# A fused differential-attention block: unrolled bodies, projection and output steps in four 128x32-tiled pieces, maxima steps over three key blocks

### What does this kernel compute?

```python
mod = (silu(c) @ wmod).reshape(4, 6, 1, -1)
sa, ca, ga, sb, cb, gb = (mod[:, i] for i in range(6))   # ga, gb kept away from 0 by 0.25
h = layernorm(x) * (1 + ca) + sa
q, k, v = h @ Wq.T, h @ Wk.T, h @ Wv.T
aw = softmax(q k^T * 8**-0.5)                            # per query/key head, 2048 x 2048
aw = aw[:, :, 0] - lam * aw[:, :, 1]
attn = aw @ v
attn = rmsnorm(attn) * subln_w * (1 - LAMBDA_INIT)
x = x + ga * (attn @ Wo.T)
h = layernorm(x) * (1 + cb) + sb
x = x + gb * (h @ (ternary(weight) * scale).T)
```

### What was edited?

Every loop over batches and bodies is written out, so the conditions on them are decided while the program is built; only the branch on the exact-maxima flag stays. A step is cut into four pieces, placed after the weighted sums of four units in a row (units 3 to 6 and 11 to 14 of a segment; 7 to 10 for the first step), and each 128x128 matmul of a step becomes four matmuls with 32 stationary columns each; transposes become matmuls with the identity as moving data. A maxima step takes three key blocks, and there are 11 of them in place of 13. The ring of PSUM slots runs on across bodies. Waits whose only purpose was to stand alone ahead of a register value are plain waits.

```diff
-    STEP_UNITS = [NB * (n // 2) + (9, 13)[n % 2] for n in range(A_STEPS + E_STEPS)]
-    M_STEPS = 8 + 1 + NC
-
-    M_GROUPS = {3: [0, 1, 2], 4: [3, 4, 5], 5: [6, 7, 8], 6: [9, 10]}
-
-    M_UNITS = {NB * s + 10 + (2 * k if s == 6 else k): i for s, steps in M_GROUPS.items() for k, i in enumerate(steps)}
-    M_UNITS |= {NB * 6 + 15: 11, NB * 7 + 9: 12}
+    PIECES = 4
+
+
+    STEP_PIECES = {NB * (n // 2) + ((7 if n == 0 else 3), 11)[n % 2] + p: (n, p)
+                   for n in range(A_STEPS + E_STEPS) for p in range(PIECES)}
+    M_BLOCKS = 3
+    M_BOUNDS = -(-NB // M_BLOCKS)
+    M_STEPS = M_BOUNDS + 1 + NC
+
+
+    M_UNITS = {NB * 3 + 8: 0, NB * 3 + 9: 1, NB * 3 + 10: 2, NB * 4 + 8: 3, NB * 4 + 9: 4, NB * 4 + 10: 5,
+               NB * 5 + 8: 6, NB * 5 + 9: 7, NB * 6 + 8: 8, NB * 6 + 10: 9, NB * 7 + 3: 10}
     S_LINKS, E_LINKS, P_LINKS = 7, 6, 4
...
-        def slot_of(n):
-
-
-            assert 2 * BODY % SLOTS == 1
-            return n % SLOTS if n < 2 * BODY - 1 else 1
+        def slot_of(body, n):
+            return (body * 2 * BODY + n) % SLOTS
+
+        def aux_before(b, gp, u, steps, outputs, maxima):
+
+            last = None
+            for v in range(u):
+                n, p = STEP_PIECES.get(v, (None, None))
+                if p == PIECES - 1 and (steps if n < A_STEPS else outputs):
+                    last = ("a", n) if n < A_STEPS else ("e", n - A_STEPS)
+                if maxima and v in M_UNITS:
+                    last = ("m", M_UNITS[v])
+            return last
...
-            with loop(nc, act, B * GP) as body:
+            for body in range(B * GP):
                 for n in range(2 * BODY):
                     u = n // PAIRS
                     act.wait_ge(scores_ready, body * (2 * BODY) + n + 1)
                     if n % PAIRS == 0:
                         act.wait_ge(pv_done, body * BODY + u + 1)
-                    nc.scalar.activation(probs[:, u % PRING, n % PAIRS, :, :], slots[slot_of(n)], ACT.Exp).then_inc(exp_done, 1)
+                    nc.scalar.activation(probs[:, u % PRING, n % PAIRS, :, :], slots[slot_of(body, n)], ACT.Exp).then_inc(exp_done, 1)
...
-            def transposes(src, c, bank):
-                for n in range(BPC):
-                    last = nc.tensor.transpose(bank[:, n * P:(n + 1) * P], src[:, n, c * P:(c + 1) * P], ident[:, :])
+            def transposed(src, c, n, bank):
+                for j in range(0, P, 32):
+                    last = nc.tensor.matmul(bank[j:j + 32, n * P:(n + 1) * P], src[:, n, c * P + j:c * P + j + 32], ident[:, :], start=True, stop=True)
                 return last
 
-            def token_products(hT, w, n0, bank):
-
-                for n in range(n0, n0 + 2):
-                    for c in range(EC):
-                        last = nc.tensor.matmul(bank[:, (n - n0) * E:(n - n0 + 1) * E], hT[:, c, n * P:(n + 1) * P], w[:, c, :],
-                                                start=(c == 0), stop=(c == EC - 1))
+            def token_product(hT, w, n, c, bank):
+
+                for j in range(0, P, 32):
+                    last = nc.tensor.matmul(bank[j:j + 32, (n % 2) * E:(n % 2 + 1) * E], hT[:, c, n * P + j:n * P + j + 32], w[:, c, :],
+                                            start=(c == 0), stop=(c == EC - 1))
                 return last
 
-            def a_step(job, i, ahead=False):
-
-                bank = ps[:, i, :] if ahead else aux
-                if i == 0:
-                    pe.wait_ge(a_normed, job + 1)
-                elif i == 2 or not ahead:
-
-                    pe.wait_ge(a_evacuated, job * A_STEPS + i)
+            def feature_product(w, f, hT, half, c, bank):
+
+                t = slice(half * (CH // 2), (half + 1) * (CH // 2))
+                for j in range(0, P, 32):
+                    last = nc.tensor.matmul(bank[j:j + 32, t], w[:, c, f * P + j:f * P + j + 32], hT[:, c, t], start=(c == 0), stop=(c == EC - 1))
+                return last
+
+            def a_piece(i, p, bank):
+
                 if i < 2:
-                    last = transposes(normed, i, bank)
-                elif i < 6:
-                    w = (wq, wk)[(i - 2) // 2]
-                    f = (i - 2) % 2
-                    for c in range(EC):
-                        last = nc.tensor.matmul(bank, w[:, c, f * P:(f + 1) * P], a_hT[:, c, :], start=(c == 0), stop=(c == EC - 1))
-                else:
-                    last = token_products(a_hT, wv, (i - 6) * 2, bank)
-                last.then_inc(a_product, 1)
-
-            def e_step(job, i, bank=aux, place=None):
+                    return transposed(normed, i, p, bank)
+                if i < 6:
+                    return feature_product((wq, wk)[(i - 2) // 2], (i - 2) % 2, a_hT, p // 2, p % 2, bank)
+                return token_product(a_hT, wv, (i - 6) * 2 + p // 2, p % 2, bank)
+
+            def e_piece(i, p, bank):
+
+                if i < 2:
+                    return token_product(e_attn, wo, i * 2 + p // 2, p % 2, bank)
+                if i < 4:
+                    return transposed(normed, i - 2, p, bank)
+                return token_product(e_hT, wf, (i - 4) * 2 + p // 2, p % 2, bank)
...
-                if i < 8:
-                    for blk in (2 * i, 2 * i + 1):
+                if i < M_BOUNDS:
+                    for blk in range(M_BLOCKS * i, min(M_BLOCKS * (i + 1), NB)):
                         for c in range(EC):
-                            at = (blk % 2) * (NS * BOX) + c * (NS // EC) * BOX
+                            at = (blk % M_BLOCKS) * (NS * BOX) + c * (NS // EC) * BOX
                             for sign in range(2):
                                 last = nc.tensor.matmul(bank[:, at:at + (NS // EC) * BOX], q_sign[:, c, sign, blk * P:(blk + 1) * P],
                                                         box_w[:, c, sign, :, :].rearrange("p h k -> p (h k)"), start=(sign == 0), stop=(sign == 1))
-                elif i == 8:
+                elif i == M_BOUNDS:
                     pe.wait_ge(m_crit_done, m + 1)
                     last = nc.tensor.transpose(aux[0:1, 0:P], m_crit[:, 0:1], ident[:, :])
                 else:
-                    last = m_transposes(i - 9)
+                    last = m_transposes(i - M_BOUNDS - 1)
...
-                pe.wait_ge(exp_done, body * (2 * BODY) + n + 1 + (n in (1, 2 * BODY - 1)))
+                pe.wait_ge(exp_done, body * (2 * BODY) + n + 1)
                 for half in range(2):
                     at = 64 * half
-                    last = nc.tensor.matmul(slots[slot_of(n)][:, half, :], keys[buf][at:at + KS_ROWS, n % PAIRS, blk * P:(blk + 1) * P],
+                    last = nc.tensor.matmul(slots[slot_of(body, n)][:, half, :], keys[buf][at:at + KS_ROWS, n % PAIRS, blk * P:(blk + 1) * P],
...
-            with loop(nc, pe, B) as b:
-                wait_alone(pe, m_flag_set, b + 1, pe_passed)
+            for b in range(B):
+                pe.wait_ge(m_flag_set, b + 1)
                 exact = pe.value_load(m_flag[0:1, 0:1], min_val=0, max_val=1)
+                pe.reg_mov(behind, 1)
                 with pe.If(exact > 0):
 
-                    with pe.If(b > 0):
...
-                with loop(nc, pe, GP) as gp:
+                for gp in range(GP):
                     body = b * GP + gp
-                    ejob = (body + (B - 1) * GP) % (B * GP)
+                    steps, outputs, maxima = b < B - 1, b > 0, b < B - 1 and gp == GP - 1
                     for u in range(BODY):
                         if u % UNITS == 0:
                             buf = u // UNITS
@@ -758,40 +752,56 @@
                             scores(body, u, n)
                         if u >= LAG:
                             weighted(body, u - LAG)
-                        else:
+                        elif gp > 0:
+                            weighted(body - 1, BODY - LAG + u)
+                        elif b > 0:
                             with pe.If(pe.snap(behind, min_val=0, max_val=1) > 0):
                                 weighted(body - 1, BODY - LAG + u)
-                        if u in M_UNITS:
+                        before = aux_before(b, gp, u, steps, outputs, maxima)
+                        if maxima and u in M_UNITS:
                             i = M_UNITS[u]
-                            with pe.If(b < B - 1):
-                                with pe.If(gp == GP - 1):
-
-                                    if i > 0:
-                                        pe.wait_ge(m_evacuated, (b + 1) * M_STEPS + i)
-                                    if i in (0, 3):
-                                        pe.wait_ge(a_evacuated, (body + NC) * A_STEPS + (7 if i == 0 else 8))
-                                    if i in (3, 6, 9, 11):
-                                        with pe.If(b > 0):
-                                            pe.wait_ge(e_evacuated, ejob * E_STEPS + {3: 1, 6: 3, 9: 5, 11: 6}[i])
-                                    m_step(b + 1, i)
```

(140 more changed lines are left out.)

215 lines of the change are left out of this document (94 added, 121 removed).

### What does the profiler show before the change?

One profiled execution on the slowest core, in us unless ns is written; L12 is line 12 of the kernel. 1 busy time (PEld: TensorE's weight loads), 2 busy tenths in 40 slices (PEclk: granted clock), 3 DMA queues, 4 the chain that ended last, 5 costly groups with the idle time before them and its releaser, 6 DMA issues.

```text
span 4187.6 us, 80093 instructions
## 1 busy us (share of the span) xinstructions
PE 3831.9 (92%) x26194; PEld 933.0 (22%) x26194; DVE 1214.3 (29%) x2854; ACT 3794.8 (91%) x4132; POOL 629.7 (15%) x401
## 2 busy tenths in 40 slices
PE   5699999999899999999989999999998999999996
PEld 2121212222122222222212222222221212222123
DVE  7322213223222222223332222222331212212124
ACT  1599999999889999999989999999999999999992
POOL 4111212111020111202012120111201011000100
PEclk8799999999999999999999999999999999999998
DMA  3302112110131313112130121313012120301201
GB/s 123 78 28 36 42 29 37 37 33 25 33 51 34 52 33 46 36 34 49 33 52 28 35 48 34 52 34 52 28 33 37 25 39 10 43 14 29 34 13 60
DMA packets 112536, 164.09 MB, mean 39 GB/s; under 512 B 18821, under 2 KB 86661, under 8 KB 111881
## 3 DMA queue, kind: packets, MB, share of 16 engines
q1 hardware_dynamic: 112072, 158.19, 20.3%
HBM read 97.82 MB, written 60.32 MB: 38 GB/s over the span
## 4 chain that ended last, share of the span: by engine, by line
issue 52%; ACT 31%; PE 10%; POOL 2%; DVE 2%; ACTq 2%; DMA 0%; POOLq 0%; DVEq 0%; SPq 0%
ACT probs L583 31%; PE ps L701 3%; PE ps L628 3%; PE ps L688 2%; PE ps L610 2%; POOL seg_rs L556 2%; ACTq L580 2%; DVE a_qk L901 0%; DVE normed L816 0%; DVE c_exp L829 0%; DMA m_scr<-wmod_sb 0%; PE ps L592 0%; POOL e_rstd L533 0%; DVE box L885 0%; DVE a_qabs L882 0%
## 5 line engine op out<-in xcount | busy, mean ns | idle before, releaser
L583 ACT ACTIVATE probs<-ps 128x1024 f32<-128x1024 f32 x4096 | 3773.5, 1269 | 217.1 <-PE ps L688 216.1
L701 PE MATMUL ps<-probs,values 128*32 128x512 f32 x16384 | 2188.6, 606 | 7.5 <-DVE seg_t L944 7.1
L688 PE MATMUL ps<-queries,keys 64*128 64x512 bf16 x8192 | 1519.9, 387 | 238.6 <-issue 30.2
L688 PEld LDWEIGHTS ps<-queries,keys 64*128 64x128 bf16 x8192 | 367.6, 93 | 2334.0 <-ACT probs L583 2251.0
L556 POOL TENSOR_TENSOR seg_rs<-seg_ms,neg_half 64x16 f32<-64x16 f32 x128 | 370.2, 2892 | 2675.7 <-DVE seg_ms L953 2675.7
L944 DVE STREAM_TRANSPOSE seg_t<-ps 128x512 f32<-128x512 f32 x128 | 91.8, 717 | 1225.9 <-PE ps L701 1224.7
L701 PEld LDWEIGHTS ps<-probs,values 128*32 128x32 f32 x16384 | 322.9, 108 | 557.7 <-issue 495.6
L955 DVE TENSOR_TENSOR seg_n<-seg_d,seg_rs 64x256 f32<-64x256 f32 x128 | 53.4, 418 | 384.6 <-POOL seg_rs L556 384.6
L927 DVE TENSOR_TENSOR e_tmp<-ps,e_gate 128x512 f32<-128x512 f32 x64 | 44.2, 690 | 351.7 <-PE ps L610 350.3
L901 DVE TENSOR_SCALAR a_qk<-ps 128x512 f32<-128x512 f32 x64 | 44.2, 691 | 339.8 <-PE ps L628 336.6
L959 DVE SCALAR_TENSOR_TENSOR seg_a<-seg_n,subln_sb 32x256 f32<-32x256 f32 x256 | 105.8, 413 | 6.0
(11 more groups left out here) (119 smaller groups left out, 1259.9 us busy)
## 6 DMA issues: line engine op xcount, KB each, us to landing
queries<-q_scr SPq DMA_DIRECT2D x384, 64.0 KB
keys<-k_scr SPq DMA_DIRECT2D x384, 64.0 KB
v_scr<-a_v SPq DMA_DIRECT2D x128, 128.0 KB, 1.9
values<-v_scr SPq DMA_DIRECT2D x32, 512.0 KB
q_scr<-a_parts SPq DMA_DIRECT2D x32, 384.0 KB, 2.5
k_scr<-a_parts SPq DMA_DIRECT2D x32, 384.0 KB, 2.5
a_x<-in_x_dram SPq DMA_DIRECT2D x16, 512.0 KB, 4.0
attn_scr<-seg_o SPq DMA_DIRECT2D x128, 64.0 KB, 1.6
```

Source lines behind the costliest of these rows:

```text
L583: nc.scalar.activation(probs[:, u % PRING, n % PAIRS, :, :], slots[slot_of(n)], ACT.Exp).then_inc(exp_done, 1)
L688: last = nc.tensor.matmul(slots[slot_of(n)][:, half, :], keys[buf][at:at + KS_ROWS, n % PAIRS, blk * P:(blk + 1) * P], queries[buf][at:at ...
L701: last = nc.tensor.matmul(pv[j:j + VW, :], values[buf][:, blk, half, :], probs[:, u % PRING, pair, half, :], start=(blk == 0), stop=(blk = ...
```

### How long did it take before?

| | |
|---|---|
| median of 3 runs | 4190.92 us (4188.63 to 4191.21) |
| the profiled execution | 4189.34 us, its span 4187.6 us |
| TensorE matmul busy | 3831.9 us (92%) |
| ScalarE busy | 3794.8 us (91%) |
| VectorE busy | 1214.3 us (29%) |
| exponentials, 4096 | 3773.5 us, idle before them 217.1 us, of which 216.1 us until a scores matmul ended |
| weighted sums, 16384 matmul records | 2188.6 us |
| scores, 8192 matmul records | 1519.9 us |
| mean granted TensorE clock | 0.98 |

### What happened to the run time?

The edit saved 3.4% of the run time.

The changed kernel takes 4045.54 us (median of 4, 4043.37 to 4052.62) against 4191.01 us; the ratio is 0.9657, 95% interval 0.964 to 0.9674.

A forecast was written before the change was run, and what follows sets the result against it. ScalarE's exponentials were taken to set the pace in the bodies. Removing 108 us of idle time at steps, giving back 43 us and gaining 15 us from loops made -80 us, so about 4111 us, between 4065 and 4150.

The forecast's parts named there:

- That ScalarE bounds the bodies and idles 1.06 us at each of 120 steps: In the sixteen bodies: ScalarE sets the pace and idles 1.06 us per projection or output step, 127 of 217 us.
- The cost of a piece and the sum of debts: At the 120 steps: 0.48 us a piece, largest debt 1.02 against 0.86 us absorbed, 0.16 us idle left; removes 108 us.
- What the loops cost: At batch boundaries and the start: loops and register branches gone should take perhaps 15 us off.
- The first step at unit 7: First transposing step, moved from unit 9: TensorE waits 3.4 us for normalized rows, 2.5 us idle in nine bodies, 22 us.
- the two batch starts: Where batches start: the earlier first transposing step makes two starts 3.7 us longer each, 7 us given back.
- The maxima steps: Between the pieces: denser maxima blocks add about 8 us.
- The second output step: Its evacuation, one unit later and ahead of the segment's transpose on VectorE, adds about 6 us.
- The strongest way to slower: At the 120 steps: a piece bound by instruction count costs 1.0 us, 144 us more, 4300 us; chance of slower 0.05.

### Why was the prediction wrong?

**The main cause of the measured outcome.** ScalarE sets the pace, and 120 projection and output steps stopped it for 1.06 us each, because TensorE did 1.92 us of other work in one block and ScalarE had only some 0.9 us of scores in store. In four pieces over four units, in the same 128x32 tiles as the weighted sum, they stop it for nothing. With the changed kernel's pieces issued together again the kernel took 4112.6 us instead of 4045.5; with the first step of a body whole at unit 10 in both, the spread is the difference between 4112.6 and 4009.3 us, 103 us. The narrow tile carries most of that: with 128x128 products the spread kernel took 4145.5 us, 100 us more than the changed one. With wide products in one block it took 4137.6 us, but there the first step stood at unit 10 and cost next to nothing, where the spread one idled ScalarE 41 us at it; so the spread of wide products is worth about 35 us, an estimate from these idle and busy times.

Written-out loops are the second cause: beside spread narrow pieces the kernel with loops and with the old maxima steps took 4112.3 us, 67 us more. Seen from the kernel before, the loops out, the steps whole, the products wide, at their new units and the new maxima steps gave 53 us (4191.0 to 4137.6), and narrow spread pieces on top 92 us.

**That ScalarE bounds the bodies and idles 1.06 us at each of 120 steps: right.** It is the 127 us that went.

**The cost of a piece and the sum of debts: the step that failed, for two errors in one.** The prediction divided the wide block of 1.92 us by four and took 0.48 us for a piece. A narrow piece measured 0.43 us: it follows the weighted sum in the same tile form, starts 0.88 us after it and has its first weights loaded 0.42 us ahead. A wide piece on its own measured 0.62 us; it starts after 1.00 us, and its first weight load begins only then, once in each piece and not once in each step. So 0.48 us was the cost of neither. With 0.43 us the debt, by which TensorE has fallen behind after the four pieces, is 4 x 0.43 - 3 x 0.30 = 0.82 us, within the 0.86 us that ScalarE absorbs (1.92 - 0.98 = 0.94 us where the loops are out); the predicted 0.16 us of idle time at a step, 19 us in all, was not there. The later start of a wide piece is what the page TensorEngine Tiling (Array Packing) of the Trainium skill states under Key Properties, that a change of tiling mode drains the engine. The trace agrees: 0.88 us from the start of the weighted sum to a piece of the same form, 1.00 us to one of the other.

**What the loops cost: 15 us were expected, 33 us went at the boundaries, the start and the end.** The idle time at three batch boundaries fell from 34.4 to 10.0 us; with loops kept beside the narrow pieces it was 29.6. The waits were put down to TensorE's issue before, 10.5 us for the longest. Timeline of the kernel before:

```profile
2124.84 0.74 SPq L355 DMA_DIRECT2D queries<-m_scr  x2
...
2139.33 1.04 PE L688 MATMUL ps<-queries,keys 64*128 64x512 bf16 x4 [10.50 <-issue]
```

They do not fit the data: the rows that the next batch needs had been requested 14 us earlier and the last data packet ended at 2134.01 us, and with loops and narrow pieces they were requested 19 us ahead and TensorE still stood for 8.3 to 8.5 us. What does move in that time is instructions. TensorE stops at 2128.83, and the instruction queues (q8 and q14) then carry five packets, at 2128.9, 2129.0, 2129.6, 2134.0 and 2135.5 us; in the 3.5 us of the same boundary in the changed kernel they carry one. The other boundaries look alike, four or five packets with loops and one without. So the wait is put down to fetching the program behind the loop's branches, which the times suggest and no run isolates. The start and the end gave 4 us each. A second price of the loops was left out: at each stop ScalarE started 0.12 us after its scores had ended, and 0.04 us where the loops are written out, so 0.08 of every 1.06 us belonged to the loops. Beyond that the written-out loops kept the body starts from costing more: with loops the normalized rows come 0.8 us later after the segment's transpose (13.8 us and not 13.0), VectorE pauses 0.5 us before its statistics, and the first wait at a body start is 3.4 and not 1.7 to 1.9 us of ScalarE's time. How this divides between branch, back edge and register wait was not tried.

**The first step at unit 7: the total was right by luck, the parts were not.** Forecast were a wait of 3.4 us for TensorE and 2.5 us of idle time in nine bodies, 22 us; measured 22.9 us. But the wait itself was shorter, 2.2 us for TensorE and 1.7 to 1.9 us for ScalarE, and a second wait of 0.7 to 1.3 us followed in six of the nine, which was not in the sum. The 3.4 us were right for a kernel with loops: there TensorE waited 3.3 to 3.4 us, and the nine bodies cost 41.1 us. After standing still for 2.24 us TensorE had a mean granted clock of 0.57 over 4 us, most of it at its level of 1.2 GHz, and the weighted sum took 1.93 us instead of 1.06. Timeline of the changed kernel there:

```profile
1357.23 0.42 PE L596 MATMUL ps<-ident,normed 128*32 128x128 f32 x8 [2.24 <-DVE normed L825]
1358.55 1.93 PE L689 MATMUL ps<-probs,values 128*32 128x512 f32 x8
```

and the stretches from that wait on, with columns window, us, PE busy, granted clock, DMA share, GB/s:

```profile
1357.00:1361.00 4.00, 3.77 (x30) 0.57 0.50 66
1361.00:1366.00 5.00, 5.00 (x60) 1.00 0.82 116
```

At the two batch starts 3.5 us were given back and not 7. With the first step alone moved to unit 10 the kernel took 4009.3 us: the two items together cost 36 us, for which the forecast had 29.

**The maxima steps: the sign was wrong.** 8 us more were expected from denser blocks of three key blocks; the 6 us that the old ones cost beyond the steps went to zero. They are at zero as well with the loops out and whole wide steps, and 4.5 us with loops, narrow pieces and the old cut of two key blocks. How it divides between the new cut, the new units and the loops was not tried.

**The second output step, about 6 us: right.** VectorE is late with the segment's transpose by 1.28 us, ScalarE idles 0.41 us in twelve bodies, 4.8 us.

**Left out: the restart.** 256 exponentials without a gap take 234.77 us, 0.917 us each, but two alone take 1.94 us: each interruption costs about 0.10 us of busy time beside the idle time. 104 interruptions fewer are the 10.5 us by which the busy time fell.

Together: 19 us for the piece, 18 for the loops, 14 for the maxima steps, 10.5 for the restarts, 3.5 for the batch starts and 1 for the output step, less 1 for the body starts, are 65 us, the distance between -80 and the -145 of the result. The piece alone would have left the forecast inside its range (4111 - 19 = 4092 us); it took several terms mis-sized in the same direction to leave it.

The strongest way to slower, a piece bound by its number of instructions at 1.0 us, did not come: eight records of 256 columns take 0.43 us. Its 4300 us do not add up either: 4191 + 144 are 4335 us, and 4363 with the 43 us given back and the 15 us gained.

### What carries over to other kernels?

Where a slower engine has a little work in store, cut side work until each piece, less the slack of the units between, fits into that store; take a piece's cost in the place where it will stand and in the tile form of its neighbours, since a quarter of a long block is not the cost of a lone piece (0.62 us against 0.48 here, and 0.43 in the neighbours' form). After moving work earlier, look at who produces its input: the one transposing step that was put 2.2 us ahead of its rows took back 36 us of what would have been 182. Count interruptions and not only idle time, and read "issue" before a loop's first instruction as the price of the loop; the instruction queues show whether the program was being fetched then.

### What did the runs show of the hardware?

- Four 128x32 matmuls of 256 columns in float32 took 0.43 us beside a weighted sum in the same tiles; one 128x128 matmul of the same work took 0.62 us there, and 0.48 us in a block of four (1.92 us). A block of four narrow pieces took 1.73 us, so the narrow piece costs the same 0.43 us alone and in a block.
- After TensorE had stood still for 2.24 us, 0.57 of its clock was granted in the following 4 us, and 1.00 again in the 5 us after. The page TensorE: Matmul & The Clock Gate of the Trainium skill, section "What's actually happening", has the same two levels, 1.2 GHz after idleness and 2.4 GHz in steady work; the cost here is read from the rows, 0.87 us more for one weighted sum.
- The boundary of the outer loop, a branch on a loaded flag included, cost ScalarE 11.0 to 11.7 us each time in the kernel before, 9.5 to 10.5 us with loops and narrow pieces, and 3.1 to 3.6 us with the loops written out, the branch on the flag being in all. TensorE's stop there had four or five instruction packets with loops and one without.
- A waiting ScalarE began its exponential 0.12 us after the scores had ended in the kernel before, at nearly every stop in the other kernels with loops, and 0.04 us after in those without.
- Writing out sixteen bodies did not raise the instruction traffic: the instruction queues moved 5.90 MB before and 5.07 MB after, and 80,093 executed instructions became 75,625. TensorE was not held up by fetching them in the bodies; stretches of 266 exponentials have no gap.
